# Edge counts made transposed from split source numbers, in blocks of 32 destinations

## The chip, the core and the metric

The kernel runs on one core of one Trainium2 chip. The metric is the device time of one launch in microseconds. A core has TensorE (matrix products, results in PSUM), VectorE, ScalarE and GpSimd (elementwise work) and a queue engine, SyncE, which here issues most transfers. Each engine has a sequencer that issues its instructions in order and also does loops, register arithmetic and waits on semaphores.

## The reference

A graph of 1250 nodes with 512 features and 20,000 directed edges (src, dst), sorted by dst, and a feed-forward layer of eight experts.

```python
loops = arange(n)
row, col = concat(src, loops), concat(dst, loops)
def gcn(x, W, b):                     # used twice, relu between
    h = x @ W
    deg = segment_sum(ones, col)
    dis = where(deg > 0, rsqrt(deg), 0)
    return segment_sum(h[row] * (dis[row] * dis[col])[:, None], col) + b
x = x + gcn2(relu(gcn1(layernorm(x))))
x = x + ffn(layernorm(x))             # top 2 of 8 experts, silu(h1) * h2, fc1 to 2 x 1024, fc2 back to 512
```

The edges are not gathered one by one. The kernel first makes a matrix C of counts (how many edges lead from source s to destination d, plus one on the diagonal), and the segment sum is then a dense product with it.

## The kernel before

The 1250 nodes are NT = 10 tiles of 128 (NP = 1280 rows). Feature products and aggregations are done with a float32 operand split into an upper part that TensorE's fast format holds (hhi) and the rest (hlo).

**Prologue.** SyncE loads edges, x and W1 (lines 265 to 276). VectorE makes from dst its number in a block of 128 and its block, and `flags` (line 689), which say per edge column and block whether the edge is in it. TensorE sums the flags (369), VectorE turns the sums into the range of edge groups that each block needs (`groups_used`, `ranges`, 716 to 735), so that a block's loop runs only over its groups. Between these VectorE normalises the ten tiles of x and makes `hot_d` (line 707), the one-hots of the destinations (128 edges by 128 destinations for each of 159 edge columns), in seven parts. TensorE transposes each normalised tile and multiplies it by W1 (383, 400); ScalarE copies (597, 601).

**Count stage.** For each of ten blocks of 128 destinations VectorE (764 to 777) and TensorE (424 to 454) run a loop with bounds held in registers; one turn takes EG = 3 edge columns of 128. VectorE makes for each a one-hot of the sources, `hot_s`, 1280 columns wide (775); TensorE multiplies `hot_d` by it in three matmuls (446) and by the flag column in a fourth (449), which gives the degree. Three slots of `hot_s` pass between them (`hot_made`, `hot_free`). Each block's counts then go out of PSUM (ScalarE, 623), are transposed by TensorE (`ct_block`, 411 to 422, 420), copied twice by ScalarE (611, 613) into CT, and GpSimd keeps what the copy lost in CTlo (352).

**Handover.** After the last block VectorE makes dis, the inverse root of the degrees (781 to 787), ScalarE hhi = dis x h (631), VectorE hlo (801), and `many`, a test whether counts are too large for the fast format (460, 789).

**After that.** `aggregate1` (475) multiplies hhi and hlo by CT, with the dis of the destinations spread over the partitions by `spread_dis` (464) behind the first piece; then the second feature product (506), `aggregate2` (511) with the second layer norm and the router beside it, the routing table, and in a second block of the program the experts (from 953). SyncE loads the first expert's six chunks of weights, `raw` (294), after the second aggregation. Each engine runs its own list in the order in which it is written; no planner is involved. The instructions that the work around the change depends on are on one VectorE list, one TensorE list and one ScalarE list.

## Time and profile before

| | us |
|---|---|
| median of 3 runs (846.54 to 847.93) | 847.5 |
| the profiled execution | 847.87 |
| its span | 846.1 |

| engine | busy us of the span |
|---|---|
| TensorE | 778.8 (92%) |
| VectorE | 525.8 (62%) |
| ScalarE | 265.4 (31%) |
| GpSimd | 129.7 (15%) |

The busy time of TensorE counts modelled ends of pipelined matmuls, so it is more than the array works. Sequencer work (register operations, branches, register loads) is not in the busy time; it has rows of its own, with a q behind the engine's name (PEldq is TensorE's, DVEq VectorE's).

### The profile page before, as it was taken

To read this page: it belongs to the slowest core of one execution; us is meant where nothing else is said; L and a number is where in the kernel's file an instruction comes from. 1 tells how busy PE (TensorE), PEld (TensorE's weight loads), DVE (VectorE), ACT (ScalarE), POOL (GpSimd) and SP (SyncE) were. 2 spreads that over 40 slices of the span, in tenths; PEclk is the share of its full clock that TensorE was granted. 3 is DMA by queue.
4 is the path that set the end of the run, shared out by engine and by line. 5 is a ranking of instruction groups with operands and counts; after the bars stand their busy time and mean duration, and the time that the engine had idled before them with its cause. 6 is when DMAs were issued, how large, how long until landed. Compare 5 with 4: busy or idle time off the path is not lost.

```text
span 846.1 us, 11820 instructions
## 1 busy us (share of the span) xinstructions
PE 778.8 (92%) x3813; PEld 580.5 (69%) x3813; DVE 525.8 (62%) x877; ACT 265.4 (31%) x377; POOL 129.7 (15%) x107
## 2 busy tenths in 40 slices
PE   4999989884999999667899999999999999999994
PEld 2445544442888888555788788878788888788883
DVE  7989888885433466579633664745767767336332
ACT  1310123246433111204422444424455444223211
POOL 3000022243000000002111121211112221112111
PEclk9999999997999999757899999999999999999998
DMA  6010000000000001449024618348558492151211
GB/s 217 1 50 0 0 1 1 1 0 2 1 1 1 4 38 51 176 200 359 17 37 161 236 26 303 107 102 307 194 204 284 151 347 38 26 174 38 31 31 25
DMA packets 20583, 83.41 MB, mean 99 GB/s; under 512 B 3074, under 2 KB 3330, under 8 KB 13376
## 3 DMA queue, kind: packets, MB, share of 16 engines
q1 hardware_dynamic: 14832, 69.52, 21.6%
q0 software_dynamic: 5712, 13.37, 8.5%
q8 instruction: 24, 0.39, 0.2%
q14 instruction: 15, 0.12, 0.1%
HBM read 70.69 MB, written 12.20 MB: 98 GB/s over the span
## 4 chain that ended last, share of the span: by engine, by line
PE 51%; DVE 2%; issue 0%; ACT 0%; POOL 0%; DVEq 0%; POOLq 0%; ACTq 0%
PE ps L1148 47%; PE ps L1128 4%; DVE wlo_a L1246 1%; POOL out L1087 0%; DVE a L1261 0%; ACT ysb L1193 0%; DVE xlo L1236 0%; ACT t L1208 0%; DVE t L1252 0%; ACT xhi L1197 0%; DVEq L1046 0%; DVEq L1045 0%; DVEq L1259 0%; DVEq L1251 0%; DVEq L1256 0%
## 5 line engine op out<-in xcount | busy, mean ns | idle before, releaser
L775 DVE TENSOR_SCALAR hot_s<-iota,src_m 128x1280 bf16<-128x1280 f16 x186 | 118.3, 658 | 19.8 <-PE ps L449 14.6
L446 PE MATMUL ps<-hot_s,hot_d 128*128 128x512 bf16 x558 | 111.5, 343 | 10.2 <-DVE hot_s L775 10.1
L1148 PE MATMUL ps<-whi,xlo 128*128 128x512 f32 x384 | 108.8, 405 | 0.0
L1148 PE MATMUL ps<-whi,xhi 128*128 128x512 f32 x384 | 106.2, 398 | 0.7 <-ACT xhi L1197 0.7
L1148 PEld LDWEIGHTS ps<-whi,xhi 128*128 128x128 f32 x384 | 72.5, 189 | 18.6 <-ACT xhi L1197 1.1
L1210 ACT ACTIVATE ahi<-ps 128x512 fp32r<-128x512 f32 x48 | 28.7, 598 | 178.2 <-PE ps L1128 178.2
L1148 PEld LDWEIGHTS ps<-whi,xlo 128*128 128x128 f32 x384 | 71.5, 191 | 15.6
L1246 DVE TENSOR_TENSOR wlo_a<-raw,whi 128x2048 fp32r<-128x2048 f32 x33 | 74.4, 2288 | 9.3 <-ACT whi L1202 9.3
L1252 DVE TENSOR_TENSOR t<-ps,bias 128x512 f32<-128x512 f32 x48 | 33.1, 690 | 63.9 <-PE ps L1148 63.8
L1148 PE MATMUL ps<-wlo_a,xhi 128*128 128x512 f32 x256 | 71.4, 401 | 0.0
L1094 POOL DMA_INDIRECT xg<-expert_inputs,next_i x25 | 26.9, 1075 | 289.1 <-DVE next_i L1241 289.1
L1087 POOL DMA_INDIRECT out<-ysb,row_i x25 | 56.9, 2278 | 78.4 <-ACT ysb L1193 78.4
L446 PEld LDWEIGHTS ps<-hot_s,hot_d 128*128 x558 | 40.3, 97 | 41.0 <-issue 14.6
L1265 DVE TENSOR_TENSOR alo<-ps,ahi 128x512 fp32r<-128x512 f32 x48 | 33.2, 691 | 55.4 <-ACT ahi L1210 55.4
L352 POOL TENSOR_TENSOR CTlo<-xn,CT 128x512 fp8e4<-128x512 f32 (+1 forms) x30 | 35.8, 1220 | 162.1 <-ACT CT L613 162.1
L1148 PE MATMUL ps<-whi,alo 128*128 128x512 f32 x192 | 58.4, 405 | 0.0
L1148 PEld LDWEIGHTS ps<-wlo_a,xhi 128*128 128x128 f32 x256 | 49.2, 192 | 12.1
L1202 ACT ACTIVATE whi<-raw 128x2048 fp32r<-128x2048 f32 x31 | 56.9, 1905 | 0.0
L1148 PE MATMUL ps<-whi,ahi 128*128 128x512 f32 x192 | 55.3, 410 | 0.0
L1257 DVE TENSOR_TENSOR a<-ps,bias 128x512 f32<-128x512 f32 x48 | 33.1, 689 | 33.6 <-PE ps L1148 33.6
L1208 ACT ACTIVATE t<-t 128x512 f32<-128x512 f32 x48 | 30.1, 628 | 54.0 <-DVE t L1252 54.0
L1148 PE MATMUL ps<-wlo_a,ahi 128*128 128x512 f32 x152 | 41.6, 395 | 0.0
(214 smaller groups left out, 1147.6 us busy)
## 6 DMA issues: line engine op xcount, KB each, us to landing
raw<-in_wall SPq DMA_DIRECT2D x33, 1024.0 KB, 6.0
raw_b<-in_wall SPq DMA_DIRECT2D x15, 1024.0 KB, 6.0
bias<-in_fc1b SPq DMA_DIRECT2D x8, 1024.0 KB, 8.5
xres<-in_x SPq DMA_DIRECT2D x3, 768.0 KB, 6.1
expert_inputs<-h1T SPq DMA_DIRECT2D x9, 256.0 KB
out<-xres SPq DMA_DIRECT2D x9, 256.0 KB
Wg<-in_W SPq DMA_DIRECT2D x2, 1024.0 KB, 8.1
xg<-expert_inputs,next_i POOLq DMA_INDIRECT x26, 3.4
```

The lines of the kernel that those rows point to most:

```text
L352: pool.tensor_tensor(CTlo[:, 4 * q:4 * q + m, b * P:(b + 1) * P], xn[:, n % 2, 0:m * P].rearrange("p (k n) -> p k n", k=m), CT[:, 4 * q:4 ...
L446: pe.matmul(o[:, lo:hi], to_tile, source[:, lo:hi], start=False, stop=False, skip_group_check=True)
L775: v.tensor_scalar(hot_s[:, j, :], iota[:, :], src_m[:, bass.ds(EG * i + j, 1)], None, ALU.is_equal)\
L1087: pool.indirect_dma_start(out, bass.IndirectOffsetOnAxis(row_i[:, :], 0), ysb[:, :], None, compute_op=ALU.add).then_inc(y_added, 16)
L1128: tr = pe.transpose(to[:, k * P:(k + 1) * P], of[:, k * P:(k + 1) * P], ident[:, :])
L1148: mm = pe.matmul(o, l[:, k, :], w(e, c)[:, k, :], start=start and n == 0, stop=stop and n == len(steps) - 1)
L1202: act.activation(chunk(upper(e, c)), loaded(e, c), ACT.Copy).then_inc(hi_act, 1)
L1208: act.activation(t1[:, q, :], t1[:, q, :], ACT.Silu).then_inc(sl_made, 1)
L1246: v.tensor_tensor(chunk(lower(e, c)), loaded(e, c), chunk(upper(e, c)), ALU.subtract)\
L1252: v.tensor_tensor(t1[:, q, :], bank(2 * q), bias[:, e % 2, q, 0, :], ALU.add)\
L1257: v.tensor_tensor(a[:, q, :], bank(2 * q + 1), bias[:, e % 2, q, 1, :], ALU.add)\
L1265: v.tensor_tensor(alo[:, q, :, :].rearrange("p k n -> p (k n)"), bank(4 + q), ahi[:, q, :, :].rearrange("p k n -> p (k n)"), ALU.subtract)\
```

## The change

The count matrix is made transposed at once. A block is now B = 32 destinations; there are NB = 40. A source number is split into its place in a tile of 128 (slo) and its tile (shi), a destination into its place in a block (dlo) and its block. For each of ET = 157 edge columns there is a stationary one-hot of slo, `stat_s` (128 edges by 128), made ahead of the loop: 72 by ScalarE (`source_places`, as relu(1 - |iota - slo|), nine batches of eight), 85 by VectorE in five parts. The moving one-hot `hot` is 320 columns wide: its place is shi x 32 + dlo, and `key` holds that plus 320 x the block, so that subtracting the block's base leaves other blocks' edges without a match. One matmul of 320 columns gives counts[slo, (shi, dlo)], which ScalarE copies from PSUM into CT (`counts_out`). Each turn of the loop now takes one edge column, with one of eight slots, whose number is the turn counter masked to three bits. Bounds are loaded for four blocks at a time.

Degrees come from a product of their own ahead of the loop: one-hots of dlo (32) and block (40) for each edge column, 157 small matmuls (`degrees`), spread to the partitions with `sel`. dis is then known early, so ScalarE and VectorE make hhi and hlo straight from the PSUM bank of each feature tile; tiles 0 to 6 ahead of the loop, 7 to 9 in quarters inside the first twelve blocks. The used groups of a block are found from the least and greatest destination of each edge column, by transposes. CTlo, Cs, h and the extra transposes are gone; where counts are too large they go into CTx as they are.

Buffers are laid over each other by hand (`arena`). `raw` is now free at the end of the second feature product, and its six loads are issued there, ahead of the stores of the rows; xn1 is a ring of four with a semaphore each, h1T a ring of three.

VectorE's list ahead of the loop is now: statistics and norm of tiles 0 to 2, xn 0 and 1, degree one-hots (80 columns), xn 2, `groups_used`, degree one-hots (77), statistics and norm of 3 to 5, xn 3, `limits`, a copy of the degrees, xn 4, dis, statistics of 6 to 8, `ranges`, norm, then hlo 0 to 6 and xn 5 to 9 with the five parts of `stat_s` between.

```diff
--- before.py
+++ after.py
...
-EG = 3
-GE = -(-EDGES // (EG * P))
-ET = EG * GE
+ET = -(-EDGES // P)
+B = 32
+NB = NP // B
+PER = P // B
+HOTW = NT * B
+HOTS = 8
+DEG_PART = 80
+ACT_HOT = 72
+ACT_BATCH = 8
+DVE_PARTS = 5
+PE_EARLY = 7
...
+        def block_bounds(engine, b):
+            _, v = nc.values_load_multi_w_load_instructions(
+                rng_i[0:1, b:b + 4, :].rearrange("p b q -> p (b q)"), engines=[engine], min_val=0, max_val=ET,
+                bass_reorder=False,
+                skip_runtime_bounds_check_because="the bounds are held to 0 .. ET where they are made")
+            return [(nc.s_assert_within(v[2 * q], 0, ET - 1, skip_runtime_bounds_check_because="under the end"),
+                     v[2 * q + 1]) for q in range(4)]
...
             sp.wait_ge(h_ps, 2 * NT)
             for i in range(3):
                 sp.dma_start(fc2b_sb[i * EX:(i + 1) * EX, :], fc2b).then_inc(fc2b_in, 16)
+            for c in range(CH):
+                sp.dma_start(raw[:, c, :], wall[c, :, :]).then_inc(raw_in[c], 16)
             for t in range(NT):
                 n = P if t < NT - 1 else TAIL
                 sp.wait_ge(xn_made, NT + t + 1)
-                sp.dma_start(rows_dram[t * P:t * P + n, :], xn1[0:n, t, :]).then_inc(rows_stored, 16)
-            sp.wait_ge(agg2_ps, NT)
-            for c in range(CH):
-                sp.dma_start(raw[:, c, :], wall[c, :, :]).then_inc(raw_in[c], 16)
-            sp.wait_ge(rows_stored, 16 * NT)
+                sp.dma_start(rows_dram[t * P:t * P + n, :], xn1[0:n, t % 4, :]).then_inc(rows_stored[t % 4], 16)
+            all_rows_stored(sp)
...
-            for n in range(3 * NT):
-                b, q = n // 3, n % 3
...
+            all_rows_stored(pool)
+            pool.wait_ge(zero_out, 32)
...
+            def degrees(part, a, b):
+                pe.wait_ge(deg_hot_made, 2 * part + 2)
+                for i in range(a, b):
+                    mm = pe.matmul(bank(0)[0:B, 0:NB], hot_dlo[:, i, :], hot_blk[:, i, :],
+                                   start=(i == 0), stop=(i == ET - 1))
+                return mm
+
+
+            pe.wait_ge(pool_made, 3)
+            pe.wait_ge(dst_ready, 1)
+            pe.transpose(bank(1)[:, 0:P], dst_f[:, 0:P], ident[:, :])
+            pe.transpose(bank(1)[0:ET - P, P:2 * P], dst_f[:, P:ET], ident[:, :]).then_inc(dstT_ps, 1)
+
+            turn_x(0)
+            h_tile(0)
+            turn_x(1)
+            h_tile(1)
+            degrees(0, 0, DEG_PART)
+            turn_x(2)
+            h_tile(2)
+            pe.wait_ge(used_made, 1)
+            pe.transpose(bank(1)[0:2 * NB, 0:P], used[:, 0, 1:3, :].rearrange("p q b -> p (q b)"), ident[:, :])
+            pe.transpose(bank(1)[0:2 * NB, P:ET], used[0:ET - P, 1, 1:3, :].rearrange("p q b -> p (q b)"),
+                         ident[0:ET - P, 0:ET - P]).then_inc(usedT_ps, 1)
+            degrees(1, DEG_PART, ET).then_inc(deg_ps, 1)
+
+
+            pe.wait_ge(degs_made, 1)
+            pe.wait_ge(pool_made, 14)
+            by_row = degs[:, :].rearrange("p (t r) -> p r t", r=PER)
+            for r in range(PER):
+                mm = pe.matmul(bank(0)[:, NB:NB + NT], sel[:, P - B - r * B:2 * P - B - r * B], by_row[:, r, :],
+                               start=(r == 0), stop=(r == PER - 1))
+            mm.then_inc(spread_ps, 1)
+            turn_x(3)
+            h_tile(3)
+            pe.wait_ge(lim_made, 1)
+            pe.matmul(bank(1)[0:1, 0:2 * NB], lim[:, :], ident[0:2 * NB, 0:2 * NB], start=True, stop=True)\
+              .then_inc(limT_ps, 1)
+            pe.wait_ge(dis_made, 1)
+            pe.wait_ge(ranges_made, 1)
+            pe.matmul(bank(1)[0:1, 0:1], many_b[:, :], ones_b[:, 0:1], start=True, stop=True)\
+              .then_inc(many_summed, 1)
+            for t in range(4, PE_EARLY):
+                turn_x(t)
+                h_tile(t)
+            for t in (PE_EARLY, PE_EARLY + 1):
+                turn_x(t)
...
             n_hot = pe.alloc_register("pe_hot")
             pe.reg_mov(n_hot, 0)
+            at_hot = pe.alloc_register("pe_slot")
             pe.wait_ge(ranges_made, 1)
-            pe.wait_ge(hot_d_made, len(PARTS_AT))
-            pe.sem_inc(hot_free, EG)
...
+            pe.wait_ge(many_found, 1)
+            pe.wait_ge(stat_act, ACT_HOT // ACT_BATCH)
+            pe.wait_ge(stat_dve, DVE_PARTS)
+            pe.wait_ge(hhi_made, PE_EARLY - 1)
+            pe.wait_ge(hlo_made, PE_EARLY - 1)
+            pe.wait_ge(pool_made, 18)
+            pe.sem_inc(hot_free, HOTS)
+
+            for b in range(NB):
+                if b % 4 == 0:
+                    bounds = block_bounds(mybir.EngineType.PE, b)
+                first, last = bounds[b % 4]
+                o = bank(b % 4)
+                if b >= 4:
+                    pe.wait_ge(ct_made, b - 3)
+                t, r = b // PER, b % PER
+
+                pe.matmul(o[:, t * B:(t + 1) * B], eye_b[:, :], eye_b[:, r * B:(r + 1) * B],
+                          start=True, stop=False, skip_group_check=True)
                 with pe.Fori(first, last) as i:
-                    for j in range(EG):
-                        pe.reg_add(n_hot, n_hot, 1)
...
+                    pe.reg_add(n_hot, n_hot, 1)
+                    pe.reg_alu(at_hot, n_hot, HOTS - 1, op=ALU.bitwise_and)
+                    s = nc.s_assert_within(pe.snap(at_hot), 0, HOTS - 1,
+                                           skip_runtime_bounds_check_because="masked to its low bits")
+                    pe.wait_ge(hot_made, n_hot)
+                    pe.matmul(o[:, 0:HOTW], stat_s[:, bass.ds(i, 1), :].rearrange("p a n -> p (a n)"),
+                              hot[:, bass.ds(s, 1), :].rearrange("p a n -> p (a n)"),
+                              start=False, stop=False, skip_group_check=True).then_inc(hot_free, 1)
+                pe.matmul(o[:, 0:1], eye_b[:, :], zero_b[:, :], start=False, stop=True,
                           skip_group_check=True).then_inc(counts_ps, 1)
-                if b >= 1:
-                    ct_block(b - 1, (0, 1))
...
+                late = PE_EARLY + b // KD
+                if late < NT:
+                    mm = h_quarter(late, b % KD)
+                    if b % KD == KD - 1:
+                        mm.then_inc(h_ps, 1)
+                    if b % KD == 1 and late + 2 < NT:
+                        turn_x(late + 2)
...
+            def source_places(n):
+                act.wait_ge(key_made, 1)
+                for q in range(ACT_BATCH):
+                    i = n * ACT_BATCH + q
+                    f = act.activation(apart[:, n % 2, q, :], iota[:, 0:P], ACT.Abs, bias=nslo[:, i:i + 1])
+                f.then_inc(apart_made, 1)
+                act.wait_ge(apart_made, n + 1)
+                act.activation(stat_s[:, n * ACT_BATCH:(n + 1) * ACT_BATCH, :], apart[:, n % 2, :, :], ACT.Relu,
+                               bias=1.0, scale=-1.0).then_inc(stat_act, 1)
...
+            def counts_out(counts):
+                for b in range(NB):
+                    act.wait_ge(counts_ps, b + 1)
+                    act.activation(counts[:, :, b * B:(b + 1) * B],
+                                   bank(b % 4)[:, 0:HOTW].rearrange("p (k n) -> p k n", k=NT), ACT.Copy)\
+                       .then_inc(ct_made, 1)
+                    late = PE_EARLY + b // KD
+                    if late < NT:
+                        if b % KD == 2 and late + 2 < NT:
+                            copy_xT(late + 2)
+                        if b % KD == 3:
+                            upper_h(late)
+
+            with act.If(large != 0):
...
+            def one_hot(out, row, of, a, b):
+                n = row.shape[1]
+                return v.tensor_tensor(out[:, a:b, :], row.unsqueeze(1).to_broadcast([P, b - a, n]),
+                                       of[:, a:b].unsqueeze(2).to_broadcast([P, b - a, n]), ALU.is_equal)
+
+            def degree_places(a, b):
+                one_hot(hot_dlo, iota[:, 0:B], dlo_f, a, b).then_inc(deg_hot_made, 1)
+                one_hot(hot_blk, iota[:, 0:NB], blk_f, a, b).then_inc(deg_hot_made, 1)
+
+            def source_places(i):
+                n = ET - ACT_HOT
+                one_hot(stat_s, iota[:, 0:P], slo_f, ACT_HOT + n * i // DVE_PARTS,
+                        ACT_HOT + n * (i + 1) // DVE_PARTS).then_inc(stat_dve, 1)
...
-            for b in range(NT):
-                if b >= 1:
-                    v.wait_ge(hot_made, n_hot)
-                link(v.scalar_tensor_tensor(src_m[:, :], blk_f[:, :], float(b), src_f[:, :],
-                                            ALU.is_equal, ALU.mult))
-                first = v.value_load(rng_i[0:1, 0, b:b + 1], min_val=0, max_val=GE - 1)
-                last = v.value_load(rng_i[0:1, 1, b:b + 1], min_val=1, max_val=GE)
+            at_hot = v.alloc_register("v_slot")
+            for b in range(NB):
+                if b % 4 == 0:
+                    bounds = block_bounds(mybir.EngineType.DVE, b)
+                first, last = bounds[b % 4]
                 with v.Fori(first, last) as i:
-                    for j in range(EG):
-                        v.reg_add(n_hot, n_hot, 1)
...
+                    v.reg_add(n_hot, n_hot, 1)
+                    v.reg_alu(at_hot, n_hot, HOTS - 1, op=ALU.bitwise_and)
+                    s = nc.s_assert_within(v.snap(at_hot), 0, HOTS - 1,
+                                           skip_runtime_bounds_check_because="masked to its low bits")
+                    v.wait_ge(hot_free, n_hot)
+
+                    v.tensor_scalar(hot[:, bass.ds(s, 1), :].rearrange("p a n -> p (a n)"), iota[:, :],
+                                    key[:, bass.ds(i, 1)], float(-HOTW * b), ALU.subtract, ALU.is_equal)\
+                     .then_inc(hot_made, 1)
+                late = PE_EARLY + (b - KD) // KD
+                if b >= KD and b % KD == 1 and late < NT:
+                    lower_h(late)
```

## Rows read from the trace of the kernel before

**Rows 1.** Head of the page: span and number of instructions.

```profile
span 846.1 us, 11820 instructions
```

**Rows 2.** Windows by stage: length; busy PE, PEld, DVE, ACT, POOL; clock; DMA share; GB/s.

```profile
0.00:56.90 56.90, 42.70 (x123) 20.62 (x124) 48.72 (x88) 12.13 (x24) 7.95 (x23) 1.00 0.24 81
56.90:197.20 140.30, 128.97 (x867) 69.34 (x865) 121.19 (x195) 33.25 (x67) 29.45 (x24) 1.00 0.03 8
197.20:211.30 14.10, 4.28 (x25) 3.00 (x23) 5.35 (x15) 11.39 (x23) 6.33 (x6) 0.67 0.01 3
...
218.10:345.00 126.90, 126.90 (x649) 107.37 (x647) 58.08 (x137) 31.20 (x53) 0.00 (x0) 1.00 0.05 18
345.00:385.80 40.80, 24.70 (x114) 18.67 (x114) 26.65 (x90) 5.59 (x18) 1.14 (x1) 0.55 0.59 227
```

**Rows 3.** Lines of the count stage: group, count, busy, mean ns, idle before, releasers.

```profile
L775 DVE TENSOR_SCALAR hot_s<-iota,src_m 128x1280 bf16<-128x1280 f16 x186 | 118.3, 658 | 19.8 <-PE ps L449 14.6 <-issue 1.9
L446 PE MATMUL ps<-hot_s,hot_d 128*128 128x512 bf16 x558 | 111.5, 343 | 10.2 <-DVE hot_s L775 10.1
```

**Rows 4.** Timeline of VectorE where the count loop begins: start, length, operation.

```profile
56.93 1.48 DVE L775 TENSOR_SCALAR hot_s<-iota,src_m 128x1280 bf16<-128x1280 f16 x3 [1.89 <-issue]
58.85 11.44 DVE L775 TENSOR_SCALAR hot_s<-iota,src_m 128x1280 bf16<-128x1280 f16 x20 [0.44 <-PE ps L449]
```

**Rows 5.** Single lines, 193 to 194 us, TensorE's sequencer: ns min/median/max, first and last start.

```profile
L439 PEldq ALU_OP  x1: 32/32/32, 193.2 to 193.2; - x1
L439 PEldq COMPARE_BRANCH  x1: 213/213/213, 193.3 to 193.3; - x1
L439 PEldq FUSED_REGOPS  x1: 41/41/41, 193.6 to 193.6; - x1
...
L446 PEldq FUSED_REGOPS  x1: 55/55/55, 193.7 to 193.7; - x1
...
L449 PEldq FUSED_REGOPS  x2: 51/51/51, 193.1 to 193.8; - x2
```

**Rows 6.** Line 771, VectorE's loop, 56 to 200 us, sequencer rows.

```profile
L771 DVEq FUSED_REGOPS  x62: 51/51/58, 56.7 to 194.3; - x62
L771 DVEq ALU_OP  x62: 40/40/40, 57.4 to 195.8; - x62
L771 DVEq COMPARE_BRANCH  x62: 50/56/73, 57.5 to 195.9; - x62
```

**Rows 7.** Line 425, loads of a loop bound, TensorE's sequencer.

```profile
L425 PEldq TENSOR_LOAD <-rng_i x9: 298/301/312, 86.9 to 186.3; - x9
```

**Rows 8.** Prologue: VectorE groups by line, then timeline rows of the ranges.

```profile
L707 DVE TENSOR_TENSOR hot_d<-iota,dst_f 128x2944 bf16<-128x2944 f16 (+1 forms) x7 | 22.3, 3181 | 0.0
L689 DVE TENSOR_SCALAR flags<-blk_f 128x159 bf16<-128x159 f32 x10 | 2.7, 343 | 0.0
L720 DVE TENSOR_REDUCE ranges_row<-ps 1x530 f32<-1x1590 f32 x1 | 1.8, 1794 | 0.0
...
50.66 0.69 DVE L727 SCALAR_TENSOR_TENSOR ranges_row<-ranges_row 1x530 f32<-1x530 f32 x1
54.43 0.15 DVE L734 TENSOR_SCALAR rng_i<-ranges_row 1x10 int32<-1x10 f32 x1
```

**Rows 9.** Handover and later: groups by line and form, then timeline rows of TensorE.

```profile
L801 DVE SCALAR_TENSOR_TENSOR hlo<-h,dis,hhi 128x512 fp32r<-128x512 f32 x10 | 6.9, 760 | 1.9 <-ACT hhi L631 1.9
L631 ACT ACTIVATE hhi<-h,dis 128x512 fp32r<-128x512 f32 x10 | 6.2, 714 | 0.0
...
L613 ACT ACTIVATE CT<-ps 128x256 fp32r<-128x256 f32 x3 | 1.1, 378 | 0.0
...
211.28 4.58 PE L486 MATMUL ps<-CT,hhi 128*128 128x512 f32 x10 [5.84 <-ACT hhi L631]
215.69 2.43 PE L486 MATMUL ps<-CT,hlo 128*128 128x512 f32 x10
...
359.17 0.41 PE L547 MATMUL ps<-mem_b,ones_b 128*128 128x8 bf16 x10
```

More of the change, by code:

```diff
@@ L40 @@
 CH = 3 * HID // D
-PARTS_AT = (1, 3, 4, 6, 7, 8, 9)
 RING = 9
@@ new lines, in h_quarter @@
+            def h_quarter(t, k):
+                if k == 0:
+                    if t == 0:
+                        pe.wait_ge(w1_in, 16)
+                    pe.wait_ge(xnT_made, t + 1)
+                    free = [s for s in range(t) if H_BANKS[s] == H_BANKS[t]]
+                    if free:
+                        pe.wait_ge(hhi_made, free[-1] + 1)
+                        pe.wait_ge(hlo_made, free[-1] + 1)
+                return pe.matmul(bank(H_BANKS[t]), xnT[:, t % 2, k, :], Wg[:, k, :],
+                                 start=(k == 0), stop=(k == KD - 1))
@@ new lines, in h_tile @@
+            def h_tile(t):
+                for k in range(KD):
+                    mm = h_quarter(t, k)
+                mm.then_inc(h_ps, 1)
[6 more added lines that the diff above has]
+            pe.wait_ge(pool_made, 3)
@@ L629, in _ @@
-            act.wait_ge(dis_made, 1)
-            for t in range(NT):
-                act.activation(hhi[:, t, :], h[:, t, :], ACT.Copy, scale=dis[:, t:t + 1]).then_inc(hhi_made, 1)
+            def source_places(n):
[7 more added lines that the diff above has]
+                               bias=1.0, scale=-1.0).then_inc(stat_act, 1)
@@ L759, in _, with normed, lower_h @@
-            ranges()
+                v.wait_ge(var_made, n)
+            def normed(t):
+                if t >= 2:
+                    v.wait_ge(xnT_ps, t - 1)
+                v.tensor_scalar(xn[:, t % 2, :], xres[:, t, :], mv[:, t, 0:1], rs[:, t:t + 1],
+                                ALU.subtract, ALU.mult).then_inc(xn_made, 1)
+            def lower_h(t):
+                v.wait_ge(hhi_made, t + 1)
+                v.scalar_tensor_tensor(hlo[:, t, :], bank(H_BANKS[t]), dis[:, t:t + 1], hhi[:, t, :],
+                                       ALU.mult, ALU.subtract).then_inc(hlo_made, 1)
@@ new lines, in _ @@
+            normed(4)
+            v.wait_ge(spread_ps, 1)
+            v.tensor_scalar(t4[:, 3, :], bank(0)[:, NB:NB + NT], 1.0, None, ALU.add).then_inc(var_made, 1)
+            v.wait_ge(var_made, 3)
+            link(v.tensor_reduce(many[:, :], t4[:, 3, :], AX.X, ALU.max))
+            link(v.tensor_scalar(many_b[:, :], many[:, :], 4000.0, None, ALU.is_gt))
+            v.wait_ge(root_made, 3)
+            rsqrt(dis[:, :], sdd[:, :], t4[:, 3, :], t4[:, 0, :], t4[:, 1, :])
+            v.sem_inc(dis_made, 1)
@@ L789, in _ @@
-            v.tensor_scalar(many_i[0:1, :], bank(5)[0:1, 0:1], 1.0, None, ALU.min).then_inc(many_found, 1)
-            v.wait_ge(many_found, 1)
-            large = v.value_load(many_i[0:1, 0:1], min_val=0, max_val=1)
-            with v.If(large != 0):
-                v.wait_ge(ctlo_made, 3 * NT)
-                for k in range(NT):
-                    v.tensor_tensor(CTx[:, k, :], CT[:, k, :], CTlo[:, k, :], ALU.add).then_inc(whole_made, 1)
-            with v.Else():
-                v.sem_inc(whole_made, NT)
```

526 lines of the change are left out of this document (266 added, 260 removed).

## The prediction

> **What bounds the kernel now.** The page's head gives a span of 846.1 us [rows 1], and the profiled execution took 847.87 us, so 1.8 us lie around the span; the median of the runs shown is 847.5, 0.4 under this execution. Next I read the table by stretches [rows 2], because a share over the whole span mixes stages. The reader is to see six stages. A prologue (0 to 56.9) in which VectorE is busy 48.7 of 56.9 us. The count stage (56.9 to 197.2), 140.3 us, with both TensorE (129.0) and VectorE (121.2) busy. A handover of 14.1 us in which TensorE works 4.3 us and waits for the last counts, the degrees' root and the scaled features. The dense products from 211.3 to 345, where TensorE has no idle time. Routing, 40.8 us. The experts, from 385.8 to the end. Each stage hands over to the next, and TensorE can't start the first aggregation before it has all counts, so a microsecond off the time at which that product starts (211.28) is a microsecond off the end, as long as the later stages keep their length.
>
> The change touches the first three stages. So the whole question is: when does the first aggregation start?
>
> Inside the count stage the groups by line [rows 3] show 186 one-hots of 1280 columns on VectorE and, for each, three wide matmuls on TensorE (558 in all). VectorE makes 20 of them in 11.44 us [rows 4], 0.57 us each. That is the pace of TensorE: 1281 columns at 2.4 GHz are 0.53 us, and [rows 3] have VectorE idle until a matmul for 14.6 of its 19.8 us. In the later blocks it is VectorE that is late (TensorE waits 10.1 us for it), for its mean is 658 ns while GpSimd works beside it. 186 turns by 0.57 are 106 us; the other 34 us of the stage are the ten block changes and those slower turns.
>
> **How a turn of a device loop is paid.** The new loop has one one-hot and one matmul in each turn, so what matters is no longer the width but what the sequencer does between. The rows of one line at a time show it [rows 5]: on TensorE's sequencer the add of the loop counter starts at 193.2, the compare and branch at 193.3 and takes 213 ns, the register work at the loop's head starts at 193.6, that of the address at 193.7, and a further address operation started at 193.1 and again at 193.8. From the one at 193.1 over the branch to the one at 193.7 are 0.6 us. That is a full turn with one address operation in it, 0.59 us when I take the gap of about 0.06 us that stands between one instruction's end and the next one's start (51 + 32 + 213 + 41 ns are 0.34 us for the four instructions from 193.1 on, four gaps 0.24 us). Before, this is hidden, since one such turn serves three one-hots and their 1.7 us of matmuls.
>
> **The change, part by part.**
>
> Loop turns. The sizes follow from the inputs: dst is sorted, there are 157 groups of 128 edges, and 40 blocks of 32 destinations; each block boundary inside a group costs one more pair. Counted from the drawn indices these are 196 turns (26 in the first block, 11 in the second, down to 3 and 4), against 62 turns of 3 before. A turn's work on the arrays shrinks: the matmul has 320 columns, 0.13 us at 2.4 GHz and 0.27 at 1.2, and VectorE's one-hot of 320 columns stands between a flags operation of 159 (0.34 us [rows 8]) and the hot_s of 1280 (three in 1.48 us [rows 4], so 0.46 us apart): at most 0.37 us each. Neither sets the pace. TensorE's sequencer does: 0.59 us as above, plus the masking of the slot number (an ALU operation of 32 ns [rows 5] and its gap, 0.1 us), 0.69 us a turn. Bounds: the mask and the second address could be packed into the register operation that is there (0.59, the row as it stands); or the two run-time addresses and the copy of the slot could each need an operation of their own (two more at 0.1, 0.89). I take 0.69, nearest the row: before, an add that a wait depends on stands as an ALU operation of its own. VectorE's sequencer has the same turn with cheaper parts (51 + 40 + 56 ns [rows 6], 57 ns of address, mask 40: 0.24 us, five gaps of 0.04 to 0.06 and the jump), 0.5 to 0.6 us, so it runs ahead in its eight slots and TensorE sets the pace. 196 by 0.69 = 135 us.
>
> Blocks. 40 instead of 10. Each has an opening and a closing matmul, a wait and a counter set, about 0.17 us beyond a turn: 7 us. The bounds are loaded for four blocks at a time, ten loads; before, one register load is 301 ns [rows 7] and two of them with their checks 1.2 us. I take 0.8 us each, 8 us (bounds 4 and 25, if eight registers are eight loads). In the first twelve blocks TensorE also issues a quarter of a feature product, 0.86 us of array time beside a loop that leaves the array three quarters idle: 3 us for issue and waits. Together 18 us.
>
> Prologue. VectorE loses the flags (2.7 us), hot_d (22.3), the reduction of the flags (1.8) and the ranges (50.66 to 54.58, 3.9) [rows 8]: 30.7 us. It gains one-hots of 157 groups by 32 + 40 columns and of 85 groups by 128, 22,184 columns; hot_d's 2944 took 3.2 us, 1.08 ns a column: 24.0 us. It also gains the used blocks (some ten small operations, 2.4 us), limits and ranges 1.2, split indices 1.2, the degree chain with its root 2.0, and seven of the ten hlo at 0.76 [rows 9]: 5.3. Together 36.1, so +5.4 us of work. It also gains hand-offs that were not there: degrees (157 small matmuls, ten of which take 0.41 us [rows 9], 6.5 us behind two feature tiles), spread, root, limit row, many, and ScalarE's last hhi. Laid out in order, VectorE waits about 6 us more (bounds 0 and 14). ScalarE takes 72 groups of the 128-wide one-hots: an SBUF activation of 512 comes every 0.62 us [rows 9], one of 128 then about every 0.30, eight and a joint one of 1024 about 3.6 us, nine batches 32 us. They lie beside VectorE and end near 66 us; if they are slower, ScalarE is late next, as TensorE's loop waits for them. The loop starts at 56.9 + 5.4 + 6 + 0.8 (first bounds, longer than the 1.9 us of issue before by less than that) = 69 us instead of 56.9.
>
> Handover. The 14.1 us of [rows 2] go: counts come out transposed, so no Cs, no transposes back, no CTlo on GpSimd; degrees, dis, hhi and hlo are done before or inside the loop. What is late next is the last block's copy on ScalarE, 320 columns: a PSUM copy of 256 is 0.38 us [rows 9], so 0.45 with a wait on each side: 1 us. The first product keeps its 6.7 us: its first ten matmuls took 4.58 us at 1.2 GHz and the next ten 2.43 at 2.4 [rows 9], and it starts behind a TensorE that works little again, as in the handover (granted clock 0.67 [rows 2]).
>
> Later. The expert weights (6 MB) are now asked for at the end of the second feature product instead of at 350.8. They lie beside the second aggregation, which reads nothing from DRAM. The row stores queue behind them on SP: 6 MB at the 227 GB/s of the routing stage [rows 2] are under 30 us, and the first ring slot is needed again four tiles (over 20 us) after its store; I cost this at nothing, 5 us if the cover fails. Gained is nothing either: before, they land beside routing, which is a chain of small VectorE steps. h1T as a ring of three and xn1 of four wait for what VectorE itself did earlier.
>
> **Sum.** 69 + 135 + 18 + 1 = 223.5 us for the start of the first aggregation with rounding, against 211.3: +12.2. Profiled time 847.87 + 12.2 = 860.1; from the median 859.7. I predict 860. If the loop holds TensorE at 1.2 GHz, its 0.27 us matmul still fits into a turn and costs nothing there.
>
> The Trainium skill ("Advanced Engine Details and Errata", Control Flow Timing) puts a compare-and-branch at about 108 ns. The branch in [rows 5] took 213 ns and its target began 0.3 us after it, so the trace differs for a taken branch; by the page's figure a turn would be 0.1 us shorter, and the estimate by that page is 840 us (rival 4).
>
> **Rivals.**
> 1. Faster: the sequencers pack the register work. Place: the loop's head on TensorE. With 0.59 us a turn the loop is 116 us, the start 204 us, 7 us earlier: 840. If the branch is also cheap, as on VectorE (56 ns [rows 6]), 0.5 us a turn gives 98 us, start 186: 823. It decides from 0.63 us a turn downward, (211.3 − 69 − 18 − 1) / 196. For it: the compiler already packs register operations. Against: a turn without any mask is 0.59 in the row. Chance 0.23, most of it at the first price.
> 2. More operations a turn: 0.85 us, 167 us, start 255: 891. For it: two run-time addresses instead of one. Against: a second address operation before is only needed for the separate flags matmul. Chance 0.12.
> 3. No visible change: a turn at 0.61 to 0.65 us or a prologue short by some us against a turn at 0.69: 847. Chance 0.07.
> 4. A cheaper taken branch in the new, shorter loop: 0.1 us less, 0.59 us a turn, 840 us. Against: the 213 ns and the 0.3 us to the target in [rows 5]. Chance 0.03.
> 5. The prologue is the longer part: ScalarE's batches take 4.6 us instead of 3.6 and TensorE starts at 78: 869. It lies on the forecast's side and widens it.
>
> **Chances and range.** The forecast with rival 5 has 0.55 (own range 851 to 875). Two runs of this kernel differ by up to 0.2%, so under 0.2% (1.7 us) is no change: faster 0.27, same 0.07, slower 0.66. The range is 838 to 884: it leaves out the cheap-branch end of rival 1 and the worst of rival 2.
>
> **What would show each step.** The start of L486's counterpart: 223 by the sum. The start of the first 320-wide one-hot: 69. TensorE's loop: 196 matmuls, with ALU operations between, one every 0.69 us where neither engine waits; VectorE idle until the matmul, not the reverse. Between the last count matmul and the first aggregation 1 us. From there to the end 635 us as before. Wrong if one-hots come faster than every 0.63 us, if VectorE sets the pace, or if the stages behind the first aggregation change their length by over 2 us.

## The result, and the profile after

The changed kernel takes 877.8 us (median of 4 runs, 873.8 to 878.3) against 847.7: a ratio of 1.035 with a 95% interval of 1.0316 to 1.0380. It is slower, as forecast, but by 30 us where 12 were forecast. The sign was right and the size was not: the term for a turn of the loop was too small, and the handover to the first aggregation was taken as gone where a branch of 3.6 us stays in it. The profiled execution has a span of 876.5 us, 30.4 more than [rows 1].

The first view is again the table by stretches (length; busy PE, PEld, DVE, ACT, POOL; granted clock; DMA share; GB/s), now cut at the four points that the forecast names. It answers [rows 2]. The clock is the granted one, as a share of 2.4 GHz.

```profile
0.00:69.16 69.16, 41.95 (x265) 21.83 (x266) 53.14 (x110) 43.24 (x104) 6.57 (x30) 0.94 0.20 67
69.16:238.16 169.00, 104.54 (x303) 33.12 (x303) 60.86 (x198) 19.48 (x43) 0.00 (x0) 0.54 0.02 7
238.16:242.36 4.20, 0.00 (x1) 0.00 (x1) 1.66 (x8) 0.44 (x1) 0.00 (x0) 0.50 0.02 4
242.36:390.00 147.64, 140.99 (x700) 120.17 (x700) 65.83 (x169) 34.18 (x58) 0.00 (x0) 0.94 0.16 61
```

The reader is to see two things. In the second row, 169 us of count stage, no engine is busy for more than 105 us. Before, in 140.3 us, TensorE was busy for 129.0 and VectorE for 121.2 [rows 2]. The work on the arrays has shrunk and the stage has grown. In the third row, 4.2 us stand in which TensorE does nothing at all.

The two groups of the loop, from the page (group, count, busy, mean ns, idle before and its releaser), answer [rows 3]:

```profile
L523 PE MATMUL ps<-hot,stat_s 128*128 x196 | 81.7, 436 | 63.4 <-issue 33.5
L955 DVE TENSOR_SCALAR hot<-iota,key 128x320 f16 x196 | 59.4, 303 | 102.5 <-PE ps L523 84.7
```

VectorE's idle time is 84.7 us of waiting for TensorE's matmul, as forecast. TensorE's is charged half to "issue" and, in its other half, to a one-hot. The timeline shows how even the pace is (start, length, operation, idle before):

```profile
76.67 0.44 PE L523 MATMUL ps<-hot,stat_s 128*128 x1 [0.40 <-DVE hot L955]
77.48 0.45 PE L523 MATMUL ps<-hot,stat_s 128*128 x1 [0.37 <-DVE hot L955]
78.33 0.45 PE L523 MATMUL ps<-hot,stat_s 128*128 x1 [0.40 <-issue]
79.15 0.44 PE L523 MATMUL ps<-hot,stat_s 128*128 x1 [0.36 <-DVE hot L955]
79.96 0.45 PE L523 MATMUL ps<-hot,stat_s 128*128 x1 [0.37 <-DVE hot L955]
```

A matmul starts every 0.82 us, whether the row names the one-hot or nothing. What fills the turn are the rows of TensorE's sequencer (ns min/median/max, first and last start; lines 517, 519, 520 and 523 between 69 and 238.5 us), which answer [rows 5]:

```profile
L517 PEldq ALU_OP  x196: 36/36/36, 69.2 to 237.7; - x196
L517 PEldq COMPARE_BRANCH  x196: 76/208/343, 69.3 to 237.8; - x196
L517 PEldq FUSED_REGOPS  x195: 41/41/46, 69.6 to 237.3; - x195
...
L519 PEldq ALU_OP  x195: 36/36/36, 69.7 to 237.4; - x195
...
L520 PEldq MOVE  x195: 29/37/37, 69.8 to 237.5; - x195
...
L523 PEldq FUSED_REGOPS  x196: 74/74/78, 69.0 to 237.6; - x196
```

Six sequencer instructions stand around each matmul. The forecast had five: the MOVE of line 520, the copy of the slot number that `pe.snap` makes, it had counted only in its upper bound. And the address operation with its wait takes 74 ns, where the one with a single run-time address took 55 [rows 5]. VectorE's turn was forecast a little short too (0.5 to 0.6 us): before its slots are full it makes a one-hot every 0.67 us, still faster than TensorE takes them.

The handover, in the timeline of TensorE and in the row of the branch of `either` (line 411, both of its executions), answers [rows 9]:

```profile
237.71 0.45 PE L523 MATMUL ps<-hot,stat_s 128*128 x1 [0.30 <-issue]
237.96 0.19 PE L526 MATMUL ps<-zero_b,eye_b 128*128 128x1 bf16 x1
242.36 4.63 PE L558 MATMUL ps<-CT,hhi 128*128 128x512 f32 x10 [4.20 <-issue]
246.79 3.21 PE L558 MATMUL ps<-CT,hlo 128*128 128x512 f32 x10
```

```profile
L411 PEldq COMPARE_BRANCH  x2: 3606/3652/3698, 238.7 to 317.2; - x2
```

Nothing is waited for: the sequencer stands 3.6 us in one compare-and-branch. The DMA queues of the same kernel between 238 and 244 us carry nothing but this:

```profile
DMA packets 2, 0.03 MB, mean 5 GB/s; under 512 B 0, under 2 KB 0, under 8 KB 0
...
q8 instruction: 2, 0.03, 2.3%
```

One of the two packets starts at 239.7, a microsecond into the branch, and the other at 243.0, 0.7 us after the branch has ended. That fits a branch over the arm for large degrees that has to fetch its target; e4 and e8 test it.

### The profile page after: what moved, and what is told of

The parts are those of the page before. It is cut to its first block, busy times and chain, and to the rows that moved or that the text cites. A ratio compares the mean times of both kernels' runs of the same rounds, so it can differ in the third digit from the quotient of the medians.

```text
span 876.5 us, 12036 instructions
## 1 busy us (share of the span) xinstructions
PE 750.2 (86%) x3372; PEld 544.1 (62%) x3372; DVE 461.4 (53%) x883; ACT 270.2 (31%) x409; POOL 92.4 (11%) x84
## 4 chain that ended last, share of the span: by engine, by line
PE 49%; DVE 2%; issue 0%; ACT 0%; POOL 0%; DVEq 0%; POOLq 0%; ACTq 0%
PE ps L1314 45%; PE ps L1294 4%; DVE wlo_a L1412 1%; POOL out L1253 0%; DVE a L1427 0%; ACT ysb L1359 0%; DVE xlo L1402 0%; ACT t L1374 0%; DVE t L1418 0%; ACT xhi L1363 0%; DVEq L1212 0%; DVEq L1211 0%; DVEq L1425 0%; DVEq L1417 0%; POOLq L1284 0%
## 5 line engine op out<-in xcount | busy, mean ns | idle before, releaser
L523 PE MATMUL ps<-hot,stat_s 128*128 x196 | 81.7, 436 | 63.4 <-issue 33.5
L955 DVE TENSOR_SCALAR hot<-iota,key 128x320 f16 x196 | 59.4, 303 | 102.5 <-PE ps L523 84.7
L523 PEld LDWEIGHTS ps<-hot,stat_s 128*128 x196 | 20.3, 107 | 122.1 <-issue 121.4
L721 ACT ACTIVATE CT<-ps 128x320 fp32r<-128x320 f32 x40 | 17.5, 437 | 142.4 <-PE ps L526 142.4
L436 PE MATMUL ps<-Wg,xnT 128*128 128x512 f32 x80 | 52.0, 785 | 6.9 <-ACT xnT L674 4.2
```

The lines of the kernel that those rows point to most:

```text
L436: return pe.matmul(bank(H_BANKS[t]), xnT[:, t % 2, k, :], Wg[:, k, :], start=(k == 0), stop=(k == KD - 1))
L523: pe.matmul(o[:, 0:HOTW], stat_s[:, bass.ds(i, 1), :].rearrange("p a n -> p (a n)"), hot[:, bass.ds(s, 1), :].rearrange("p a n -> p (a n)" ...
L955: v.tensor_scalar(hot[:, bass.ds(s, 1), :].rearrange("p a n -> p (a n)"), iota[:, :], key[:, bass.ds(i, 1)], float(-HOTW * b), ALU.subtrac ...
```

## The experiments

Single runs here can lie some us apart for no change in the code (e1 and e2 below), so the single ones are read by their stages and not by their totals. The stages are read from start to start of three instructions: the first count matmul, the last, and the first aggregation product. From the last count matmul to that product are 4.65 us in the changed kernel, 4.2 of them after TensorE's last matmul has ended.

**e1, e2: a spare register operation in each turn.** In e1 on TensorE, in e2 the same on VectorE:

```
+            pad = pe.alloc_register("pe_pad")
...
+                    pe.reg_alu(pad, n_hot, 63, op=ALU.bitwise_and)
                     pe.wait_ge(hot_made, n_hot)
```

> One more register operation (a mask into a spare register) in each of the 196 turns of the count loop, on TensorE's sequencer alone. Theory: TensorE's sequencer sets the pace of the loop, 0.81 us a turn, so each turn grows by what one such operation takes there from its start to the next one's, 0.09 to 0.10 us: the loop goes from 169 to about 187 us (+18), and the span from 876.5 to about 894. Rival A (VectorE, or the way from one engine to the other and back, sets the pace): the operation lies in TensorE's waiting time, and the loop stays at 169. Rival B (the array at half its clock sets the pace): also 169.

> The same spare register operation in each of the 196 turns, on VectorE's sequencer alone. Theory (TensorE's sequencer sets the pace): VectorE's turn alone takes 0.67 us while TensorE has not yet taken its first slots, against 0.81 for TensorE's; with 0.08 more it is 0.75, still the shorter, so loop and span stay within 1 us of 169 and 876.5. Rival A (VectorE sets the pace, or the two engines' chains add up): +0.08 x 196 = +16 us.

Spans: 876.7 and 873.6 us, so by the text of the expectation e1 speaks against the theory. But the traces hold no such operation: both runs have 12,036 instructions, as many as the changed kernel, and a turn of e1 on TensorE has the same register instructions. The result was never read, and the operation was dropped on the way to the chip. e1 says nothing about the theory; the two are repeats of the changed kernel. As such they are worth something: e2 is 3 us shorter, 2.2 of it in the count loop. There a turn takes 0.80 us instead of 0.81, and TensorE's MOVE is recorded with 29 ns instead of 37; why is open. The granted clock was 0.59 instead of 0.54 between 69 and 245 us, but by e7 below the clock doesn't set the turn. So 3 us between two single spans prove nothing.

**e5, e6: the same question with an operation that is used.** The slot number is masked twice, each result feeding the next; e6 does it on VectorE.

```
-                    pe.reg_alu(at_hot, n_hot, HOTS - 1, op=ALU.bitwise_and)
+                    pe.reg_alu(low, n_hot, 4 * HOTS - 1, op=ALU.bitwise_and)
+                    pe.reg_alu(at_hot, low, HOTS - 1, op=ALU.bitwise_and)
```

> The slot number on TensorE is masked twice (first to 0 to 31, then to 0 to 7), each result used by the next, so that one more register operation is really issued in each of the 196 turns, on TensorE alone. Theory: TensorE's sequencer sets the pace, and each turn grows by the 0.09 to 0.10 us from one such operation's start to the next one's: loop 169 to about 187 us, span 876.5 to about 894. Rival A (VectorE, or the way to it and back) and rival B (the array at half its clock): the loop stays at 168 to 170.

> The same double mask on VectorE alone. Theory: VectorE's turn goes from 0.67 to about 0.75 us, still under TensorE's 0.81, so loop and span stay within 1 us of 169 and 876.5 (3 us less if the clock of the products of h is the better one). Rival A (VectorE sets the pace, or the chains add up): +0.08 x 196 = +16 us.

e5: span 894.2 (+17.7), from first to last count matmul 186.6 us instead of 168.6. e6: span 876.9, that stretch 168.5. Both have 12,232 instructions, 196 more than the changed kernel, one for each turn. The rows of e5, sequencer and then timeline of TensorE, show the operation and what it does to the pace:

```profile
L520 PEldq ALU_OP  x195: 36/36/36, 69.8 to 255.5; - x195
...
L521 PEldq ALU_OP  x195: 32/32/32, 69.9 to 255.6; - x195
...
76.72 0.45 PE L525 MATMUL ps<-hot,stat_s 128*128 x1 [0.50 <-DVE hot L957]
77.62 0.44 PE L525 MATMUL ps<-hot,stat_s 128*128 x1 [0.46 <-DVE hot L957]
78.57 0.45 PE L525 MATMUL ps<-hot,stat_s 128*128 x1 [0.50 <-DVE hot L957]
79.47 0.44 PE L525 MATMUL ps<-hot,stat_s 128*128 x1 [0.46 <-DVE hot L957]
```

Matmuls now start every 0.92 us, 0.09 later than before for an operation of 32 ns: what it costs is its own time and the gap behind it. 18.0 us by 196 turns are 0.092 us. These rows name the one-hot of line 957 as what ended the idle time, and yet one operation more on TensorE moves everything by its full price and one more on VectorE nothing. In e6 VectorE alone, before its slots are full, makes a one-hot every 0.74 us, still under 0.82:

```profile
70.47 0.30 DVE L957 TENSOR_SCALAR hot<-iota,key 128x320 f16 x1 [0.44 <-issue]
71.21 0.30 DVE L957 TENSOR_SCALAR hot<-iota,key 128x320 f16 x1 [0.44 <-issue]
```

Rival A falls: VectorE sets no pace.

**e7: half the columns in each matmul.** The kernel leaves out the counts of the upper half of the sources, so only the count loop is read. The edit also widens each block's opening matmul from 32 to 320 columns, so that the whole bank is written (not shown); e3, the same without that, left part of the bank unwritten and gave no result.

```
-                    pe.matmul(o[:, 0:HOTW], ...
-                              hot[:, bass.ds(s, 1), :]...
+                    pe.matmul(o[:, 0:HOTW // 2], ...
+                              hot[:, bass.ds(s, 1), 0:HOTW // 2]...
```

> The matmul of each turn takes only the first 160 of the 320 columns of the hot tile, and the block's opening matmul takes 320 columns instead of 32 (so the counts are others than the reference's, and later stages work on other numbers; only the count loop is read). All that the sequencers issue stays. Theory: the turn stays at 0.81 us from matmul to matmul and the loop at 169 us, up to 10 more for the wider opening matmuls (40 times 288 columns). Rival B (the array at a granted clock of 0.5 sets the pace): 160 columns fewer at 1.2 GHz are 0.13 us a turn, which makes 0.68 us from matmul to matmul and 26 us less in the loop.

First to last count matmul: 168.5 us, as with 320 columns, though the opening matmuls are wider. The matmul itself has shrunk, from 0.44 to 0.31 us, and the idle time has taken it over:

```profile
77.21 0.31 PE L523 MATMUL ps<-hot,stat_s 128*128 x1 [0.50 <-issue]
78.02 0.31 PE L523 MATMUL ps<-hot,stat_s 128*128 x1 [0.50 <-DVE hot L955]
78.84 0.31 PE L523 MATMUL ps<-hot,stat_s 128*128 x1 [0.51 <-DVE hot L955]
```

Rival B falls: neither the width of the matmul nor the array's granted clock of 0.5 costs anything inside the turn.

**e4: the arms of the branch change places.**

```
-                with pe.If(large != 0):
-                    products(CTx, lambda part: part.bitcast(F32))
+                with pe.If(large == 0):
+                    products(CT, lambda part: part)
                 with pe.Else():
-                    products(CT, lambda part: part)
+                    products(CTx, lambda part: part.bitcast(F32))
```

> On TensorE the two arms of the branch over the aggregation's products change places: the condition becomes (large == 0), and the arm that is used here falls through instead of being jumped to past the other one. Theory: the 3.6 us of the compare-and-branch between the last count matmul and the first aggregation product are the fetch of code that lies behind a jump over the other arm; with the used arm next in order the 4.2 us between the two become 0.6 to 1.5, and the span goes from 876.5 to about 873. Rival C (the time is the branch's own or the wait for the branch's value, wherever the arm lies): still 4.2 us. Rival D (the fetch has only moved: the jump at the end of the used arm over the other one pays it): 4.2 becomes about 1, and some 3.6 us appear at the end of the first aggregation.

From the last count matmul to the first aggregation product: 1.1 us instead of 4.65. But the span is 876.6, no gain. The row of the branch's line says why: it now stands four times, for each arm ends in a jump over the other.

```profile
L411 PEldq COMPARE_BRANCH  x4: 83/1759/3833, 240.5 to 382.9; - x4
```

The condition itself takes 83 ns when its arm follows. The jump at the end of the first aggregation takes 3.83 us, and the two instruction packets have moved to 286 to 296 us. Some of it lies beside matmuls already queued, but the second product's first matmul starts 1.98 us after the first product's last one, where it was 0.13. That is rival D, in part: of 3.5 us gained 1.85 come back. The rest of the missing gain lies ahead of the edited place: the count loop starts 1.8 us later. Between 37.5 and 40.9 us the granted clock was 0.50 in this run and 1.00 in the changed kernel's, and the eight matmuls of a feature tile there took 5.13 us instead of 3.70.

**e8: no branch.** The kernel leaves out TensorE's arm for large degrees, which these inputs don't use, so that nothing is jumped over.

> TensorE has no branch over the aggregation's products: the arm for large degrees, which this input does not use, is left out. With the arms swapped the branch took 83 ns, the gap before the first product fell from 4.2 to 0.7 us, and the jump over the other arm at the end of the used one took 3.8 us, of which 1.85 us showed before the second product. Theory (jumping over the other arm costs a fetch of 3.6 to 3.8 us, wherever it stands): without any jump both are gone, the gap before the first aggregation product is 0.3 to 0.8 us, none opens before the second product, and the span is 3.5 us under 876.5, about 873. Rival C (new code costs its fetch whether it is jumped to or run into): a gap of 3 to 4 us is still found at one of the two places.

Span 873.0, 3.5 under the changed kernel. The first aggregation product follows the last count matmul by 1.07 us, now released by the copy of the last counts, and the second product's first matmul follows the first product's last one by 0.12. No instruction packet arrives in either window.

```profile
238.16 0.44 PE L520 MATMUL ps<-hot,stat_s 128*128 x1 [0.30 <-issue]
238.42 0.19 PE L523 MATMUL ps<-zero_b,eye_b 128*128 128x1 bf16 x1
239.23 1.62 PE L555 MATMUL ps<-CT,hhi 128*128 128x512 f32 x3 [0.62 <-ACT CT L718]
```

Rival C falls: code that is run into costs no visible fetch, code behind a jump over an arm costs 3.3 to 3.8 us of TensorE's sequencer over all runs. The Trainium skill ("Runtime: NRT & Kernel Launch", Instruction fetch mechanics) has this as a rule: a taken branch to a target outside the instructions already fetched waits for a DMA of them. The packet within the 3.6 us agrees with it, as do the 208 ns of the loop's branch, whose target is near. What fills the time of the branch besides that packet, which takes 1.2 us, no run here shows.

**g2, g3, g4: the turn shared among several edge columns.** If a turn is what costs, fewer turns with several matmuls each must win, even with more matmuls. Groups of EG columns, with EG static slots, so that mask and copy go too. The limits of a block are divided by EG and rounded on VectorE, and the arms are swapped as in e4.

```
                 with pe.Fori(first, last) as i:
-                    pe.reg_add(n_hot, n_hot, 1)
-                    pe.reg_alu(at_hot, n_hot, HOTS - 1, op=ALU.bitwise_and)
-                    s = nc.s_assert_within(pe.snap(at_hot), 0, HOTS - 1, ...)
-                    pe.wait_ge(hot_made, n_hot)
-                    pe.matmul(o[:, 0:HOTW], stat_s[:, bass.ds(i, 1), :]..., hot[:, bass.ds(s, 1), :]..., ...)
+                    for j in range(EG):
+                        pe.reg_add(n_hot, n_hot, 1)
+                        pe.wait_ge(hot_made, n_hot)
+                        pe.matmul(o[:, 0:HOTW], stat_s[:, bass.ds(EG * i + j, 1), :]..., hot[:, j, :], ...)
```

> The count loop walks groups of three edge columns with three static slots (no mask, no copy of the slot): 92 turns of three matmuls (276) in place of 196 turns of one; the two limits of a block are divided by three and rounded on VectorE (three small instructions more), and the arms of TensorE's branch are swapped. Theory: a turn costs TensorE's sequencer 0.62 us (0.81 less mask and copy, 0.19) and 0.26 for each further column (one register operation of 0.1 and the address operation and matmul of 0.16), 1.14 us for three; 92 x 1.14 = 105 us, and 10 us around the blocks as now (169 less 196 x 0.81), so the loop takes 115 us instead of 169, the swap gives 1.5, and the time is about 822 us (ratio to before 0.97). Rival B (now the array binds: 276 matmuls of 320 columns at 1.2 GHz are 74 us, the products of h 24, the small ones 15): 113 to 125 us, time 822 to 832. Rival E (three slots are too few, each column waits for the round trip between the engines): over 1.4 us a turn, 130 us and more, time over 838.

> The same with groups of two: 118 turns, 236 matmuls, two slots. Theory: 118 x 0.88 = 104 us and 10 around the blocks, loop 114 us, time about 821 us, within 3 us of groups of three. Rival E (the round trip over two slots sets the pace; a matmul, its release, a compare on VectorE of 0.3 us and the wait are some 0.8 to 0.9 us for each use of a slot): 118 x 1.0 or more, time 835 and more, clearly behind groups of three.

> The same with groups of four: 79 turns, 316 matmuls, four slots. Theory: 79 x 1.40 = 111 us and 10, loop 121 us, time about 828 us, some 6 us behind groups of three, since each edge column too many costs 0.26 and each turn saved gives 0.62. Rival B (the array at half its clock: 84 us for the counts, 24 and 15): 123 to 130, time 830 to 837.

| kernel | turns | matmuls | first to last count matmul, us | time, us | ratio to before, 95% |
|---|---|---|---|---|---|
| changed | 196 | 196 | 168.6 | 877.8 | 1.035 (1.0316 to 1.0380) |
| groups of 2 | 118 | 236 | 132.8 | 845.6 | 0.9974 (0.9955 to 0.9993) |
| groups of 3 | 92 | 276 | 113.0 | 819.9 | 0.9669 (0.9645 to 0.9692) |
| groups of 4 | 79 | 316 | 112.5 | 818.4 | 0.9652 (0.9625 to 0.9679) |

The loop column is from the traced executions; that of groups of three took 824.9 us, 5 over its median, and its loop starts at 73.9 us where the others start at 69 to 70, behind 10 us of prologue at a granted clock of 0.5 where the changed kernel has 3.4.

Groups of three came out at 820 for a theory of 822, in a loop of 113.0 us where the theory had 115 and rival B began at 113. Their trace sets B aside all the same. At a granted clock of 0.5, twelve matmuls stand without idle time, 1.06 us for three:

```profile
76.14 4.25 PE L523 MATMUL ps<-hot,stat_s 128*128 128x320 bf16 x12
```

Near 124 us, where three of them take 0.76 instead of 0.98 us, the turn is no shorter (1.08 us, 0.32 of it idle).

Groups of two missed by 24 us, 19 of them in the loop, and there they missed as rival E had it. The stages after the first product's start took 638.7 us instead of 634.2 in the traced run; why is open. The timeline of VectorE and then of TensorE in groups of two:

```profile
71.69 0.57 DVE L955 TENSOR_SCALAR hot<-iota,key 128x320 bf16<-128x320 f16 x2 [0.48 <-PE ps L523]
72.74 0.57 DVE L955 TENSOR_SCALAR hot<-iota,key 128x320 bf16<-128x320 f16 x2 [0.48 <-PE ps L523]
...
77.39 0.71 PE L523 MATMUL ps<-hot,stat_s 128*128 128x320 bf16 x2 [0.34 <-DVE hot L955]
78.44 0.71 PE L523 MATMUL ps<-hot,stat_s 128*128 128x320 bf16 x2 [0.34 <-DVE hot L955]
```

Each engine waits in each turn, VectorE 0.48 us for a matmul and TensorE 0.34 for a one-hot. When both wait for each other, neither is the bound: it is the round trip over too few slots. A turn is 1.05 us, not 0.88. Here the named releaser does mean what it says, and TensorE's sequencer bears it out: the address operation, which waits for the one-hot, starts 0.24 to 0.29 us after the operation at the loop's head. In groups of four the rows name a one-hot too, but that step takes 0.10 us there, with no wait in it:

```profile
76.56 1.01 PE L523 MATMUL ps<-hot,stat_s 128*128 128x320 bf16 x4 [0.28 <-DVE hot L955]
77.85 1.01 PE L523 MATMUL ps<-hot,stat_s 128*128 128x320 bf16 x4 [0.28 <-DVE hot L955]
```

Four columns take 1.29 us where 1.40 were expected; that is why it isn't 6 us behind groups of three but level with it. Its loop of 112.5 us is also under the 123 of rival B, whose half clock didn't hold here: the granted clock was 0.87 over that loop. A further column costs 0.23 to 0.24 us and not 0.26: with static slots the address operation is back at 55 ns.

The groups change two things at once, the number of turns and the work in each. A turn of one column without mask, copy and second run-time address would be 1.29 less three further columns, 0.585 us, where the changed kernel has 0.81. Over 196 turns that alone would be about 44 of the 56 us that the loop lost (an estimate; no run takes the three away and keeps 196 turns). Whether more slots than columns would bring the loop further down was not tried.

## Why the forecast was short by 18 us, step by step

- **Start of the loop: right.** 69 forecast; the first one-hot starts at 68.69 and the first count matmul at 69.16. The twelve us over [rows 4] are the prologue's own, and TensorE waits in it for ScalarE's last hhi, until 67.15. The split was a little off and evened out: VectorE had 4.1 us more of work where 5.4 were forecast, and 7.6 more of idle time where 6.8 were.
- **Who sets the pace: right.** TensorE's sequencer, shown by e5 against e6 and e7.
- **The size of a turn: this step failed.** The term was 0.69 us, and it measured 0.81 to 0.82 (159 us for 196 turns where 135 were summed, +24). The 0.59 of a bare turn held, by the 0.585 of groups of four, and so did 0.1 for the mask, by e5. (The four operations and four gaps of the forecast add up to 0.58.) What was missing is the copy of the slot as an operation of its own, for which e5 gives the price of one such operation as 0.092 us, and the address operation's 74 ns instead of 55. Over 196 turns these are 18 and 4 to 5 us. The prediction had both in its upper bound of 0.89 and in rival 2, and set them aside because they had no row of before. They couldn't have one: before, the slot was static. Rival 1, packing, may have happened at the loop's head: the add of line 518 has no row of its own and there is one operation of 41 ns. The mask, which depends on that add, was not packed.
- **Blocks: too dear.** 18 us forecast; 169.0 less 159 are 10 (−8). The bounds of four blocks, eight registers, came in one load of 0.59 us, where 0.8 stood.
- **Handover: this step failed too.** 1 us forecast, 4.2 measured (+3.2). The forecast counted all 14.1 us of before as gone, asked only which engine or data is late next, and put TensorE's wait down to counts, root and scaled features, as the row does that names ScalarE's hhi behind 5.84 us [rows 9]. But 3.7 of the 14.1 us were this branch, at line 374 then, and the change keeps it. It starts at 207.5, ends at 211.2, and the first product starts at 211.28. The first hhi, which the row names, was ready by 207.4: ten of them take 6.22 us from 206.65. So the branch ended that wait and not the hhi. What it cost the kernel before was not run; as the later hhi came only every 0.6 us, some of it lay beside them. In the changed kernel nothing lies beside it, and e8 shows 3.5 us for it. The copy of the last counts, which the forecast had as the limit, then shows at just 1.07 us. The sequencer's row and ScalarE's timeline in the kernel before:

```profile
L374 PEldq COMPARE_BRANCH  x2: 3703/3705/3707, 207.5 to 285.9; - x2
...
206.65 6.22 ACT L631 ACTIVATE hhi<-h,dis 128x512 fp32r<-128x512 f32 x10
```

- **Clock: half right.** The loop holds TensorE at a granted clock of 0.54, that is mostly at 1.2 GHz, and e7 shows that this costs nothing within a turn. The first product's first twenty matmuls took 4.63 + 3.21 us against 4.58 + 2.43 [rows 9], 0.8 more: the second ten had a granted clock of 0.74 where they had 1.00 before, so the clock rose later. What the clock costs the products of h within the loop was not separated.
- **Later stages: right.** 634.1 us from the first aggregation product to the end against 634.8, with the 0.8 us of the first product in it. The stages together lost nothing by the earlier loads of the expert weights; the loads were not tested by themselves.

0.2 + 23.6 − 7.8 + 3.2 make 19.2 us over the terms of the forecast, which add up to 223.2 where it wrote 223.5: the first aggregation starts at 242.4. (Its chances by direction, 0.27 faster and 0.66 slower, are 0.26 and 0.67 by its rivals.) With the later stages' −0.7 that is the measured span. Rival 1 (faster) needed a turn under 0.63, and the turn was 0.81. Rival 4 needed a cheaper taken branch. The Trainium skill ("Advanced Engine Details and Errata", Control Flow Timing) has about 108 ns for a compare-and-branch. The trace doesn't agree: the row of line 517 has 208 ns as its median, where it is taken, and 76 as its least, where it falls through, and the measurement decides. Rival 5 did not happen. Rival 2 (more operations a turn) had the right mechanism, and at 0.85 us a little too high a price. It named the second run-time address as the extra operation; that went into the existing one for 19 ns, and the extra operation was the slot's copy.

## What to carry to other kernels

Count a device loop by its turns first: on TensorE each turn here cost 0.6 us of branch, counter and address work before any mask or copy, and 0.09 for every further register operation, so a turn must hold more than that in matmuls, or several of them. A quarter of the columns for each group of edges made the loop slower; giving each turn three or four of them, with static slots, made the same algorithm 3.3 and 3.5% faster than the old kernel. When a change is to take a wait away, look in the sequencer's rows at what really ended that wait: if the releaser that the row names was ready long before, something else stands there, and it may stay.

## What the runs showed of the hardware

- A taken compare-and-branch over a large arm cost 3.3 to 3.8 us on TensorE's sequencer. One instruction packet came within it and one behind it; falling through took 83 ns (e4), and with no branch both packets were gone (e8).
- A register operation recorded with 32 ns cost 0.092 us of a loop that the sequencer bounds (e5).
- The releaser in a row need not be what set the pace: in e5 the rows named VectorE and only TensorE's sequencer mattered, and at the handover of before the row named an hhi that had been ready for over 3 us. More work on one engine, and then on the other, tells it apart; so does the sequencer's row beside it.
